# Decoder layer: the last attention step in front of slot 0's rows, row scatters in front of value biases, rows normalised four slots ahead

## What was changed

Four things are reordered; no instruction is added or removed.

- PE: group 7's context product, added affinities and values come ahead of slot 0's transpose; the last prefix count comes right behind slot 0's hidden product. ScalarE and VectorE follow the same order.
- POOL, stage B: in steps 4 to 6 the row scatters stand ahead of the value biases (`add_bv`), and those of group 7 move to step 6.
- POOL, slots: `scatter(s)` comes first, then `normal(s + 4)`, where it was `normal(s + 3)` and then `scatter(s)`.
- VectorE takes the last routing batch's columns ahead of slot 0, and its alphas one slot earlier.

```diff
--- before.py
+++ after.py
@@ -496,18 +496,25 @@
                     pool.wait_ge(S["r_row"], i)
                 ln_rstd(pool, 2, i)
 
-            READY_AT = {0: 3, 1: 4, 2: 5, 3: 5}
-
             def step_b(i):
                 if i > 0:
                     rstd_2(i - 1)
-                if i + 2 < G:
+                if i == 3:
                     add_bv(i + 2)
-                if i + 3 < G:
                     rstd_b(i + 3)
-                for g in range(G):
-                    if READY_AT.get(g) == i:
-                        rows_out(g)
+                    rows_out(0)
+                elif i == 4:
+                    rows_out(1)
+                    rstd_b(i + 3)
+                    add_bv(i + 2)
+                elif i == 5:
+                    rows_out(2)
+                    rows_out(3)
+                elif i == 6:
+                    add_bv(G - 1)
+                else:
+                    add_bv(i + 2)
+                    rstd_b(i + 3)
 
             for i in range(G - 1):
                 step_b(i)
@@ -535,7 +542,7 @@
                     out_offset=bass.IndirectOffsetOnAxis(ap=scatter_col[k], axis=0),
                     bounds_check=NB * T - 1, oob_is_err=False).then_inc(scat[k], 16)
 
-            AHEAD = 3
+            AHEAD = 4
             normal(0, 0, 0)
             normal(1, 1, 0)
             rstd_2(G - 2)
@@ -543,20 +550,21 @@
             rows_out(G - 3)
             normal(2, 2, 0)
             rstd_2(G - 1)
+            normal(3, 3, 0)
 
             def serve(s, k, turn, more=True):
+                scatter(s, k % 2)
                 if more:
                     normal(s + AHEAD, (k + AHEAD) % RING, turn + (k + AHEAD) // RING)
-                scatter(s, k % 2)
 
             for s in range(PEEL):
                 serve(s, s % RING, s // RING)
                 if 1 <= s < 3:
                     rows_out(G - 3 + s)
-            with pool.Fori(0, (LOOP - PEEL) // RING) as it:
+            with pool.Fori(0, (LOOP - PEEL) // RING - 1) as it:
                 for k in range(RING):
                     serve(RING * it + k + PEEL, k, it + PEEL // RING)
-            for s in range(LOOP, SLOTS):
+            for s in range(LOOP - RING, SLOTS):
                 serve(s, s % RING, s // RING, s + AHEAD < SLOTS)
             pool.wait_ge(scat[0], 16 * ((SLOTS + 1) // 2))
             pool.wait_ge(scat[1], 16 * (SLOTS // 2))
@@ -862,12 +870,13 @@
             for i in range(G - 1):
                 step_b(i)
             probs_t(G - 1)
+            g_part(G - 1)
+            added_affinity(G - 1)
+            v_part(G - 1)
             xT(0, 0)
-            g_part(G - 1)
             hidden(0, 0, 0)
-            added_affinity(G - 1)
+            prefix(len(BATCHES) - 1)
             xT(1, 1)
-            v_part(G - 1)
 
 
             def y_part(s, par):
@@ -890,7 +899,6 @@
                 y_part(s, k % 2)
 
             hidden(1, 1, 0)
-            prefix(len(BATCHES) - 1)
             xT(2, 2)
             y_part(0, 0)
             for s in range(1, PEEL):
@@ -1136,8 +1144,6 @@
                 if e_next is not None:
                     affine(s + 1, e_next)
                 if isinstance(s, int) and s == 1:
-                    copy_prefix(LAST_OF[G - 1])
-                elif isinstance(s, int) and s == 2:
                     exp_top(LAST_OF[G - 1])
                 round_hT(s, par, 0)
                 round_w2(s, par, 0, e)
@@ -1150,13 +1156,14 @@
             round_w2(0, 0, 0, expert(0))
             round_w2(0, 0, 1, expert(0))
             copy_prT(G - 1)
+            copy_gT(G - 1)
+            copy_affinities(G - 1)
             affine(0, expert(0))
-            copy_gT(G - 1)
             relu(0, 0, expert(0), 0)
             relu(0, 0, expert(0), 1)
-            copy_affinities(G - 1)
             round_hT(0, 0, 0)
             round_hT(0, 0, 1)
+            copy_prefix(LAST_OF[G - 1])
             affine(1, expert(1))
             for s in range(1, PEEL):
                 if s == RING:
@@ -1640,17 +1647,19 @@
 
             expert = Experts(dve, 0)
             sums_rcp(G - 1)
+            row_columns(G - 2)
             w2_rest(0, 0, 0, expert(0))
             w2_rest(0, 0, 1, expert(0))
-            row_columns(G - 2)
+            affinities(LAST_OF[G - 1])
+            hot_expert(LAST_OF[G - 1])
+            add_attn(G - 1)
+            dve.wait_ge(S["b_x2"], GB * G)
+            ln_stats(dve, 2, G - 1)
             relu_hi(0, 0, expert(0))
             hT_rest(0, 0, 0)
             hT_rest(0, 0, 1)
-            add_attn(G - 1)
-            affinities(LAST_OF[G - 1])
-            hot_expert(LAST_OF[G - 1])
-            dve.wait_ge(S["b_x2"], GB * G)
-            ln_stats(dve, 2, G - 1)
+            row_columns(G - 1)
+            top_affinity(LAST_OF[G - 1])
             dve.wait_ge(S["ld_b2"], 16)
             late = late_table()
             for s in range(PEEL):
@@ -1658,10 +1667,7 @@
                     expert = Experts(dve, RING)
                 slot(s, s % RING, s // 2, expert)
                 if s == 0:
-                    row_columns(G - 1)
-                    top_affinity(LAST_OF[G - 1])
                     ranks(LAST_OF[G - 1])
-                elif s == 1:
                     alphas_of(LAST_OF[G - 1])
                 next(late, None)
             assert next(late, None) is None
```

## The computation

```python
x = x + ssm(layernorm(x))                      # in_proj, conv of 4 taps, scan, out_proj
q, k, v = layernorm(x) @ Wq.T + bq, ctx @ Wk.T + bk, ctx @ Wv.T + bv
x = x + softmax(q @ k.T) @ v
# experts, on xl = layernorm(x)
e = argmax(xl @ centroids.T)                   # one of 8 for each token
h = relu((layernorm(xl) * ln_g[e] + ln_b[e]) @ w1[e].T + b1[e])      # 256 -> 1024
y = xl + h @ w2[e].T + b2[e]                   # 1024 -> 256
a = sigmoid(xl @ centroids[e])
x = x + a * y + (1 - a) * xl
```

## The kernel as it stood

| | before |
|---|---|
| median of 3 runs | 625.57 us |
| profiled execution, its own time | 625.77 us |
| its span in the trace | 623.6 us |
| PE (TensorE matmul) busy | 561.3 us, 90% |
| DVE (VectorE) busy | 488.0 us, 78% |
| ACT (ScalarE) busy | 438.1 us, 70% |
| POOL (GpSimd) busy | 273.7 us, 44% |
| mean granted PE clock | 0.954 |

### Its profile

How to read it: one execution, slowest core, us unless ns; L and a number is a source line. 1 busy time by engine, 2 the same in 40 slices (tenths; PEclk the granted TensorE clock), 3 DMA queues, 4 the chain that set the end, 5 groups by cost and what they waited for, 6 DMA issues and landing times.

```text
span 623.6 us, 13215 instructions
## 1 busy us (share of the span) xinstructions
PE 561.3 (90%) x3802; PEld 499.2 (80%) x3802; DVE 488.0 (78%) x1079; ACT 438.1 (70%) x975; POOL 273.7 (44%) x275
## 2 busy tenths in 40 slices
PE   4969998999989978999985988999999999999992
PEld 4646766767667766889875988999999999999991
DVE  3759999999998958587884885887877777877872
ACT  4688887878878754565633675788788788788780
POOL 3102240422403327366775547565555455555431
PEclk8888999999999988998995997999999999999997
DMA  8800000000000000367747455556656656556600
GB/s 293 257 2 0 1 2 1 0 0 0 1 0 1 2 1 17 102 210 237 245 165 262 189 188 210 168 192 192 222 176 192 216 174 201 207 177 192 215 15 0
DMA packets 44010, 76.82 MB, mean 123 GB/s; under 512 B 3295, under 2 KB 31456, under 8 KB 43844
## 3 DMA queue, kind: packets, MB, share of 16 engines
q1 hardware_dynamic: 40292, 66.80, 33.1%
q0 software_dynamic: 3408, 8.53, 3.7%
q10 hardware_dynamic: 272, 1.05, 0.5%
HBM read 66.76 MB, written 10.52 MB: 124 GB/s over the span
## 4 chain that ended last, share of the span: by engine, by line
PE 62%; ACT 12%; DVE 11%; issue 7%; POOL 4%; DMA 2%; ACTq 0%; DVEq 0%; POOLq 0%; SPq 0%
PE bank L857 21%; PE bank L880 6%; PE bank L882 6%; PE bank L881 6%; PE bank L649 5%; PE bank L592 4%; DVE xc L1204 4%; PE bank L595 2%; PE bank L729 2%; ACT xnA L921 2%; ACT sp L952 2%; ACT sp L947 2%; POOL expert_rows L482 2%; PE bank L842 1%; PE bank L641 1%
## 5 line engine op out<-in xcount | busy, mean ns | idle before, releaser
L857 PE MATMUL bank<-arena,w 128*128 128x128 f32 x1248 | 147.1, 277 | 0.6 <-ACT arena L1106 0.6
L857 PEld LDWEIGHTS bank<-arena,w 128*128 128x128 f32 x1248 | 144.2, 194 | 1.0 <-issue 1.0
L432 POOL TENSOR_TENSOR yv<-yv,gz 128x512 f32<-128x512 f32 x32 | 52.9, 1664 | 142.1 <-DVE yv L1229 142.1
L1605 DVE TENSOR_TENSOR w_lo<-w_sb,w_hi 128x1024 fp32r<-128x1024 f32 x78 | 97.1, 1246 | 13.2 <-ACT w_hi L1130 12.0
L1114 ACT ACTIVATE arena<-bank,lane_sb 128x128 f32<-128x128 f32 x234 | 68.7, 366 | 51.5 <-PE bank L857 47.1
L880 PE MATMUL bank<-w_hi,hT_hi 128*128 128x256 f32 x312 | 92.4, 296 | 1.7 <-DVE arena L1612 1.7
L881 PE MATMUL bank<-w_lo,hT_hi 128*128 128x256 f32 x312 | 88.9, 285 | 0.0
L882 PE MATMUL bank<-w_hi,hT_lo 128*128 128x256 f32 x312 | 88.9, 285 | 0.0
L1130 ACT ACTIVATE w_hi<-w_sb 128x1024 fp32r x78 | 82.9, 1064 | 0.6 <-issue 0.6
L533 POOL DMA_INDIRECT layer_out<-arena,scatter_cols x39 | 39.6, 1016 | 98.7 <-DVE arena L1620 89.7
L1204 DVE SCALAR_TENSOR_TENSOR xc<-bank,lane_sb,xc 128x508 f32<-128x508 f32 (+2 forms) x96 | 64.6, 736 | 10.8 <-ACT xc L927 10.6
(11 more groups left out here) (194 smaller groups left out, 1117.6 us busy)
## 6 DMA issues: line engine op xcount, KB each, us to landing
w<-in_w_t SPq DMA_DIRECT2D x39, 1024.0 KB, 5.3
w_sb<-in_w_t SPq DMA_DIRECT2D x8, 1024.0 KB, 6.9
x_flat<-expert_rows SPq DMA_DIRECT2D x39, 132.0 KB, 2.1
x_flat<-in_x SPq DMA_DIRECT2D x1, 3072.0 KB, 15.6
arena<-in_ctx_t SPq DMA_DIRECT2D x8, 256.0 KB, 3.5
arena<-in_ctx SPq DMA_DIRECT2D x8, 256.0 KB, 3.4
expert_rows<-arena SPq DMA_DIRECT2D x1, 1056.0 KB, 8.5
uu<-in_in_w_t ACTq DMA_DIRECT2D x1, 1024.0 KB, 6.3
```

The source lines that it names most:

```text
L857: mm = matmul(hidden_bank(par, half)[:, f * P:(f + 1) * P], w1_now[k][:, d * F + at:d * F + at + P], xT_d[:, d, :], start=(d == 0), stop=( ...
L1605: v.tensor_tensor(w2_lo[par][:, fs, :], split(w2_sb[:, bass.ds(e * (KF * D) + half * 4 * D, 4 * D)], 4), w2_hi[par][:, fs, :], ALU.subtrac ...
```

## A guess before measuring

The prediction took PE to bound the expert stage, busy 50.00 us of 50, so only two waits in the transition into it could pay. 5.5 us from each made 11 us, giving 614.5 us, range 611 to 620.

## On the chip

Change in run time: +0.83%.

The changed kernel takes 632.02 us (median of 11 runs, 629.04 to 634.44), the kernel before in the same comparison 626.82 us (median of 11). The ratio is 1.0083, 95% interval 1.0062 to 1.0105: slower by 0.8%, or 5.2 us.

A forecast was written before the change was run, and what follows sets the result against it.

The forecast's parts named there:

- The first wait: PE's 7.04 us wait for slot 0's normalised row, to be filled by the last attention step: 5.5 us gain, bounds 4 to 6.5.
- The prefix count of 1.90 us: On PE, between hidden product 1 and slot 0's output: moves into ScalarE's rounding time, part of the first wait's 5.5 us.
- The earlier row load: Slot 0's row load, at 330.47 us before, goes out some 3 to 5 us earlier, so PE finds the row ready.
- The clock: PE's low clock behind the second wait: 0.90 granted over 23 us of full work, 2.3 us, most of it to go.
- The second wait: PE's 4.35 us wait at 376.72 us for slot 5's row goes, with most low clock: 5.5 us gain, bounds 4 to 6.6.
- The steady slots: Expert stage's steady slots: scatter before row changes nothing, since PE sets the pace, 50.00 us busy in 50 us.
- The mechanism named for a slower kernel: VectorE and ScalarE wait for last group's rstd behind POOL's eight scatters; PE starved some 12 us, clock drops: 628 us.

## Review

### Why the prediction was wrong

The change reordered work around the passage from attention to the expert slots. It was forecast to bring 625.6 us down to 614.5 (611 to 620); it brought 626.8 up to 632.0, ratio 1.0083 (1.0062 to 1.0105).

**Main cause.** It is the last attention step in front of slot 0's row. With PE's, ScalarE's and VectorE's order put back and POOL's new order kept, the kernel took 623.6 us, ratio 0.9964 (0.9930 to 0.9997): the step's place makes the difference between 0.4% faster (only just clear of noise) and 0.8% slower, 7.5 us (1.0083 less 0.9964, of 626.8). That step is a chain: PE transposes the probabilities, ScalarE copies them, PE forms the context product, ScalarE copies it, PE forms affinities and values. Before, slot 0's transpose and hidden product (32 products of PE) stood between the links, so PE worked while ScalarE copied. Moved ahead of slot 0's row, nothing stands between them. In the changed kernel PE waited 2.02 and 0.69 us inside the chain and ran at half clock all through it (granted clock 0.50 from 329 to 348 us): 11.2 us from the transposed probabilities to slot 0's transpose, and then two hidden products of 5.49 and 5.44 us, where the kernel before took 5.07 and 3.81. POOL had slot 0's row 10 us before PE asked for it.

**The first wait, forecast at 5.5 us of gain.** The prediction said that the step's work would fall inside the 7.04 us wait for slot 0's row, and that the row would at the same time come 3 to 5 us earlier. This is the step that failed, and it failed twice. It counted PE's own durations (1.89 us for the values), not the chain through ScalarE, where two weight roundings, 2.0 us together, stand in front of the first copy. And it counted the wait as there to be filled while another part of the change was taking it away: with only POOL's row scatters moved ahead of its value biases the row's transpose came 4.7 us earlier and right behind the probabilities, with no wait. The two gains exclude each other. With the attention step moved alone, the wait being still there, the ratio was 1.0049 (1.0019 to 1.0079): even then the chain took 12.1 us from transposed probabilities to slot 0's transpose, which before lay 8.1 us apart, the wait included.

**The prefix count of 1.90 us**, forecast to go where ScalarE is rounding. It does stand there now, but slot 0's output product begins 16.4 us behind slot 0's transpose, before 16.7. The attention step's products (1.9, 1.0 and 1.9 us before) left this stretch as well; waits for ScalarE of 1.15 and 1.49 us and the slow hidden products took their place. With the attention step moved alone, where both hidden products ran at full clock, the stretch was 13.1 us.

**The earlier row load.** It was issued 4.8 us earlier, as forecast, and the row came 0.5 us earlier on the clock of the trace (332.26 against 332.78), 2.0 us if the later start of this execution is taken off. Four row loads of 132 KB went out 2.8 us behind two weight loads of 1 MB each, and POOL had the first row 6.6 us after its issue; before, with the weight loads 9.4 us ahead, it had taken 2.3 us. That the weight loads held the row back is likely; no run separates it. A cost came with it that the prediction had not seen: the value biases now run beside VectorE's routing, whose instructions took 0.49 to 0.76 us in place of 0.22, and the prefix count waited 3.50 us for it, before 1.03 (3.43 us with that order of POOL alone). The Trainium skill, "SBUF — State Buffer", section "Who interferes with whom", says that a VectorE instruction with two inputs in SBUF contends with a GpSimd instruction that reads SBUF, and that the port pair is locked, not shared. The trace agrees: two-input instructions of 0.22 us stretched up to 0.76 beside POOL's additions, and the next of the same shape, behind them, took 0.23.

**The clock**, which the prediction priced only behind the second wait. PE was at its lower level in the kernel before, too, in one stretch from 327 to 340 us, falling in a wait of 1.21 us and staying low through the 7.04 us wait for slot 0's row. In the changed kernel it fell after the 3.50 us wait, did not come back in the chain (329 to 348 us), and fell once more under the second hidden product (356 to 358 us), behind a wait of 1.49 us; the same PE instructions were busy 8.0 us longer. With 68 idle products in the waits the clock was 1.00 from 320 to 345 us and the kernel took 627.6 us, ratio 1.0039, although those products overran the waits by 3.5 us; with ScalarE's roundings moved behind the chain, both hidden products took 3.81 us and the ratio was 1.0020. So the low clock was a part of the loss, near 3 us of it or more; how the rest splits between clock and waits stays open. That both hidden products ran at the lower clock for a part of their time stands in the changed kernel's trace alone: with the attention step moved alone, and with the roundings later, it was back for both. The Trainium skill, "TensorE: Matmul & The Clock Gate", section "What's actually happening", states that the throttled state is the default and that recent activity releases it; the trace agrees, as with PE kept busy the clock was 1.00 from 320 to 345 us, where it had been 0.50 for most of that time.

**The second wait, forecast at 5.5 us of gain.** This step failed, too: the wait did not go; it moved. With POOL's slot order alone (rows normalised four slots ahead) the kernel took 626.7 us, ratio 1.0001 (0.9970 to 1.0033), and the 4.35 us wait for slot 5's row became waits of 2.33 and 2.21 us for the rows of two later slots. Slot 5's row now comes ahead of the four scatters of group 6, but POOL first waits for that row's load (0.50 us) and normalises it (instructions of 0.55 and 2.42 us), so the scatters end later and hold back the next row: in the changed kernel they ran from 380.46 to 386.6 us, then slot 2's scatter, and slot 6's row came at 388.72, with PE waiting 2.39 us, and 0.19 us more for slot 7's. The eight scatters still stand between the same few rows. A low clock was not avoided here either, 0.93 over 377 to 400 us, before 0.90.

**What held.** The steady slots did not change (50.00 us busy in 50 us, clock 1.00). The mechanism named for a slower kernel, VectorE and ScalarE waiting for the last group's rstd behind POOL's eight scatters, is not what the runs showed: PE's long waits stood ahead of slot 0.

Open: the trace of the attention step alone shows slot 0's output product only 0.4 us later than before, while its timed ratio gives about 3 us. Its profiled execution (627.09 us, mean granted clock 0.958) was among the faster of its ten, and the slowest (633.01 us) has the lowest mean clock, 0.942. That slower executions keep the half clock for longer would fit; no trace of one is there to show it.

### What to carry to other kernels

Before work is moved into a wait, take the length of its whole chain over all engines, not its time on the waiting engine, and check that no other part of the change removes the wait. Two pieces of work that both hop between engines are best interleaved, so that one fills the other's hops; put one behind the other, they pay every hop, and PE may pay the low clock on top. A wait caused by a block of work on another engine moves to the next consumer when the order is shifted by one; splitting the block, or taking it off that engine, is what is left to try; no run here did.

### What the runs showed of the hardware

- PE stayed at the lower clock from 329 to 348 us although none of its waits there was over 2.02 us, and fell again at 355 us behind waits of 1.15 and 1.49 us; with idle products in the waits the clock was 1.00 over both.
- The contention between POOL and VectorE goes both ways: POOL's 128x256 normalisation of a row took 2.64 us beside VectorE's two 128x1024 weight rests, and 0.55 us without them, in the changed kernel.
- The 28 idle f32 products of 128x128 stand in the trace as 56 instructions and took 6.42 us at full clock, 0.115 us for each instruction (6.42 by 56), so they overran the wait of 3.50 us they were meant to fill.
